# Reordering the first three steps of a fused attention and mixture-of-experts kernel

**Trace summary.** How to read it: one execution, slowest core, us unless ns; L and a number is a source line. 1 busy time by engine, 2 the same in 40 slices (tenths; PEclk the granted TensorE clock), 3 DMA queues, 4 the chain that set the end, 5 groups by cost and what they waited for, 6 DMA issues and landing times.

```text
span 646.7 us, 10883 instructions
## 1 busy us (share of the span) xinstructions
PE 580.8 (90%) x3590; PEld 465.7 (72%) x3590; DVE 363.6 (56%) x769; ACT 202.4 (31%) x365; POOL 304.6 (47%) x314
## 2 busy tenths in 40 slices
PE   5795799999999999999997897459999999999991
PEld 4573688788778787787784675348888888888870
DVE  4786474865965855757646479114444444444441
ACT  3323051351441431522415452013333333333330
POOL 1325084094283481570651558424555555555532
PEclk9798799999999999999999899879999999999996
DMA  7800020423302302200652221932222222222200
GB/s 268 299 2 6 28 98 26 63 77 46 116 4 66 100 0 66 99 2 33 239 197 90 94 74 26 297 95 53 81 82 75 78 80 74 74 77 86 76 29 21
DMA packets 41348, 54.92 MB, mean 85 GB/s; under 512 B 10720, under 2 KB 33760, under 8 KB 41152
## 3 DMA queue, kind: packets, MB, share of 16 engines
q1 hardware_dynamic: 30336, 33.86, 16.8%
q0 software_dynamic: 6176, 15.66, 7.9%
q10 hardware_dynamic: 4784, 4.72, 2.2%
HBM read 36.47 MB, written 18.15 MB: 84 GB/s over the span
## 4 chain that ended last, share of the span: by engine, by line
PE 77%; issue 10%; DVE 5%; POOL 3%; DMA 2%; ACT 1%; SPq 0%; POOLq 0%; DVEq 0%; ACTq 0%
PE duo L1264 42%; PE duo L1557 10%; PE duo L1426 7%; PE duo L1300 4%; PE duo L1452 4%; PE duo L1321 3%; PE duo L1567 2%; PE duo L1527 1%; DMA bias_g<-L_attn_b_g 1%; PE duo L1419 1%; PE duo L1368 1%; PE duo L1355 1%; DVE hot L1056 1%; DMA xz<-xz_d,seat 1%; POOL seat_d L787 1%
## 5 line engine op out<-in xcount | busy, mean ns | idle before, releaser
L1264 PE MATMUL duo<-w_gu_hi,xsT 128*128 x312 | 108.4, 409 | 2.4 <-issue 2.4
L1264 PE MATMUL duo<-x1T,wsgu 128*128 128x512 f32 x384 | 94.7, 398 | 1.5 <-DVE hT L948 1.5
L1264 PEld LDWEIGHTS duo<-x1T,wsgu 128*128 128x128 f32 x384 | 71.5, 190 | 17.7 <-DVE hT L948 1.9
L1222 DVE SCALAR_TENSOR_TENSOR eh<-duo,seat,e_act 128x512 f32<-128x512 f32 x39 | 29.3, 751 | 87.3 <-PE duo L1264 87.3
L1557 PE MATMUL duo<-w_dn,ehT 128*128 x312 | 74.0, 380 | 2.1 <-ACT ehT L709 1.6
L728 POOL TENSOR_TENSOR turned<-turned,swapped 128x1024 f32<-128x1024 f32 x16 | 38.3, 2415 | 74.2 <-DVE swapped L888 74.2
L1264 PEld LDWEIGHTS duo<-w_gu_hi,xsT 128*128 128x128 f32 x312 | 59.3, 190 | 15.0 <-issue 3.0
L828 POOL DMA_INDIRECT out_rows<-of,seat x39 | 40.1, 1029 | 63.4 <-DVE of L1241 63.4
L1557 PEld LDWEIGHTS duo<-w_dn,ehT 128*128 128x128 f32 x312 | 56.3, 190 | 8.7 <-issue 2.6
L1264 PE MATMUL duo<-w_gu,xsT 128*128 x156 | 61.2, 392 | 0.0
L530 ACT ACTIVATE sims<-duo 128x256 f32<-128x256 f32 x64 | 21.2, 381 | 114.4 <-PE duo L1300 114.4
(11 more groups left out here) (137 smaller groups left out, 984.5 us busy)
## 6 DMA issues: line engine op xcount, KB each, us to landing
w_gu<-L_ffn_gate_up_proj SPq DMA_DIRECT2D x8, 1024.0 KB, 9.2
x_in<-x_t SPq DMA_DIRECT2D x8, 512.0 KB, 5.9
x_res<-L_attn_x SPq DMA_DIRECT2D x8, 512.0 KB, 4.2
xz_d<-zs SPq DMA_DIRECT2D x8, 512.0 KB, 4.9
x_d<-x SPq DMA_DIRECT2D x7, 512.0 KB, 5.0
xz_d<-x SPq DMA_DIRECT2D x7, 512.0 KB, 5.6
w_dn<-L_ffn_down_proj ACTq DMA_DIRECT2D x7, 512.0 KB, 7.6
rot<-rotation SPq DMA_DIRECT2D x1, 1024.0 KB, 8.6
```

Of the source, the lines that this page charges most:

```text
L1222: nc.vector.scalar_tensor_tensor(out=eh[:, :], in0=duo[s % 2][:, 1, :], scalar=f32(seat[:, s, :])[:, 2:3], in1=e_act[:, :], op0=ALU.mult, ...
L1264: last = mm(out_, left(a, k), right(b, k), start=start and k == 0 and n == 0, stop=stop and k == kt - 1 and n == len(PASSES) - 1)
```

**Starting point.**

| | before |
|---|---|
| median of 3 runs | 647.68 us (647.41 to 649.87) |
| the profiled execution's own time, its span | 648.98 us, 646.7 us |
| PE busy | 580.8 us, 90% |
| DVE busy | 363.6 us, 56% |
| ACT busy | 202.4 us, 31% |
| POOL busy | 304.6 us, 47% |
| chain that ended last | PE 77%, issue 10%, DVE 5%, POOL 3%, DMA 2% |
| mean granted TensorE clock | 0.963 of full |

**Task.**

```python
# x: 16 sequences x 256 tokens x 256 features, 8 heads of 32
q, k, v, g = (x @ w + b for each of the four projections)
q, k = theta_shift(q), theta_shift(k)          # rotary: x*cos + i(x)*sin
sim  = (q @ k.T / sqrt(32)) * decay_mask       # causal, no softmax
ret  = sim @ v                                 # then normalised by head: mean, variance
attn = (silu(g) * (ret_normed * gn_weight + gn_bias)) @ w_o + b_o
x1   = layernorm(x + attn)
shared = silu(x1 @ shared_gate_w) * (x1 @ shared_up_w) @ shared_down_w
routed = the one expert of 8 with the highest router logit, on x1 * sigmoid(logit)
out  = layernorm(x1 + shared + routed)
```

**Modification.** Start: the three-pass projections of pair 0 begin as soon as the high parts are there, and wait for the low parts only ahead of the passes that read them. On DVE the first product goes ahead of the low part of the gate weights, the low part of the v weights ahead of the first swap, and the v bias ahead of the second swap. The low part of the second x is made on POOL, between its two `turn` additions, and no longer on DVE.

Step 1: `group_norm(0)`, which writes the first y, stands between masks 1 and 2 of pair 1 and no longer behind all masks and two low parts. PE does `v_project(2)` between the transposes of y and the output product of pair 0, and DVE adds its bias there.

Step 2: the q and k projections of pair 2 use `duo[2]` for the first two and `duo[3]` for the others, each of the latter after one half of the output sum of pair 0. On DVE the layer norm's statistics and moments go ahead of all four products. PE does the transposes of x1 ahead of those of ret, ACT likewise its copies of them.

```diff
@@ q_k_bank
             if t == 0:
                 return duo[3 - s // 2][:, s % 2, :]
+            if t == 2:
+                return duo[2 + s // 2][:, s % 2, :]
             return duo[3][:, s % 2, :]
@@ ACT, steps
-                    squared(a)
+                    if t != 2:
+                        squared(a)
                 if has(f):
                     x1_hi(f)
+                    if t == 2:
+                        squared(a)
@@ POOL
+            def second_x_lo():
+                for k in range(KT):
+                    pool.wait_ge(sig.xT_hi, KT + k + 1)
+                    nc.gpsimd.tensor_tensor(xT_of(1)[:, 1, k, :], x_in[:, k, :], f32(xT_of(1)[:, 0, k, :]), ALU.subtract)\
+                        .then_inc(sig.xT_lo, 1)
...
                     turn(t, 0)
+                    if t == 0:
+                        second_x_lo()
                     turn(t, 1)
@@ DVE, start
+            dve.wait_ge(sig.first_in, 16 * 3)
+            products(0, 0)
             dve.wait_ge(sig.wg_in, 16)
             rest_of_vg(3, slice(D, 2 * D))
-            dve.wait_ge(sig.first_in, 16 * 3)
-            products(0, 0)
...
             products(0, 1)
+            rest_of_vg(4, slice(0, D))
             swap(0, 0)
-            rest_of_vg(4, slice(0, D))
             products(0, 2)
             products(0, 3)
+            v_biased(0)
             swap(0, 1)
-            v_biased(0)
-            x_lo(1)
@@ DVE, steps
                 if t == 2:
+                    statistics(f)
+                    moments(f)
                     products(t, 0)
-                    statistics(f)
                     products(t, 1)
-                    moments(f)
...
-                    v_biased(t)
+                    if t != 2:
+                        v_biased(t)
                 if t == 1:
                     variance(a)
-                    for n in range(4):
-                        masked(t, n)
-                    later_weights_lo()
+                    masked(t, 0)
+                    masked(t, 1)
+                    group_norm(a)
+                    masked(t, 2)
+                    masked(t, 3)
...
                 if t == 1:
-                    group_norm(a)
+                    later_weights_lo()
                 if has(a) and t < PAIRS:
                     gated(a)
+                if t == 1:
+                    v_biased(t + 1)
@@ PE, project
+                if t == 0:
+
+                    pe.wait_ge(sig.xT_hi, KT)
+                    pe.wait_ge(sig.w_hi, g + 1)
+                    for n, (a, b) in enumerate(PASSES):
+                        if n == 1:
+                            pe.wait_ge(sig.xT_lo, KT)
+                        if n == 2:
+                            pe.wait_ge(sig.w_lo, g + 1)
+                        for k in range(KT):
+                            last = mm(q_k_bank(t, s), wqk[:, side, a, k, P * g:P * (g + 1)], xT_of(t)[:, b, k, :],
+                                      start=n + k == 0, stop=n == len(PASSES) - 1 and k == KT - 1)
+                    last.then_inc(sig.qk_ps, 1)
+                    return
                 pe.wait_ge(sig.xT_lo, KT * (t + 1))
-                if t == 0:
-                    pe.wait_ge(sig.w_lo, g + 1)
+                if t == 2:
+
+                    pe.wait_ge(sig.retT_ok, 2 * t)
+                    if s > 1:
+                        pe.wait_ge(sig.z_ok, s - 1)
@@ PE, steps
-                if has(t):
+                if has(t) and t != 2:
                     v_project(t)
+                if t == 2:
+                    x1_transposes(f)
                 if has(a):
                     ret_transposes(a)
-                if has(f) and t <= PAIRS:
+                if has(f) and 2 < t <= PAIRS:
                     x1_transposes(f)
...
                 if has(a) and t < PAIRS:
                     y_transposes(a)
+                if t == 1:
+                    v_project(t + 1)
```

More of the change, by code:

```diff
@@ L1330, in v_project @@
                 else:
+                    pe.wait_ge(sig.xT_lo, KT * (t + 1))
                     pe.wait_ge(sig.s_diag, 8 * t)
@@ L1365, in x1_transposes @@
                     pe.wait_ge(sig.retT_ok, 2 * (f + 2))
+                    if f == 0:
+                        pe.wait_ge(sig.prod_ok, 4 * 2 + 2)
                 for k in range(KT):
```

**Effect.** Change in run time: -2.4%.

The changed kernel takes 631.33 us (median of 4 runs, 630.86 to 632.38) against 647.54 us before (4 runs, 647.36 to 649.87), measured beside it. The ratio is 0.9757 with a 95% interval of 0.9726 to 0.9789: 16.2 us less, nearly twice the 8.6 us forecast. The profiled spans differ by 16.5 us (646.7 against 630.2).

A forecast was written before the change was run, and what follows sets the result against it. The prediction took TensorE to bound the kernel nearly everywhere after 75 us, with waits on DVE and ACT before. Its terms, 2.3 for the start and 6.3 for steps 1 and 2, sum to 8.6 us: 639.0 us, range 636.0 to 643.0.

The forecast's parts named there:

- Where the change acts, and that it is faster: Acts only ahead of 75 us, while the pipeline fills; faster by over 0.5%, chance 0.89.
- The start: Second-pair projections: low part of second x on POOL ends near 23.8 us, so PE starts some 2.3 us earlier.
- From the last values to the router: Steps 1 and 2: 28.3 us falls to about 21.5, 6.8 saved, less about 0.5 for the clock.
- The four single terms: Steps 1 and 2: waits of 3.83 and 2.40 us, output product 5.69 against 3.62, about 1.2 of DVE waits.
- The forward count of 21.5 us: Last values (60.8 us) to the router, counted as about 21.5 us where it had been 28.3.
- the 0.5 us held back for a clock that stays low: Steps 1 and 2: about 0.5 us taken off the 6.8 saved, for a low clock over the transposes.
- The layer norm of pair 0 still comes in time: With projections in two double banks, saving about 1.2 us of waits for DVE, pair 0's layer norm stays in time.
- The rest is dense on PE and should keep the gain: Nearly everywhere after 75 us TensorE bounds the kernel, so the 8.6 us gained ahead should be kept.

The follow-up runs named there:

- shifted by 2.75 us: Changed kernel with 12 more matmuls on PE, results unread, ahead of step 3's similarities: 634.82 us against 647.94 for the kernel before, ratio 0.9801.

**Why the prediction was right in its direction and wrong in its size.**

The main cause of the outcome is the stretch from the last values of pair 1 to the first router, 28.33 us before and 19.00 after: 6.29 us of PE's idle time are gone, and the same matmuls take 3.04 us less, because PE no longer stands still for 3.83 and 2.40 us, after which its granted clock was low (0.64 of full from 60 to 70 us, where they lie). With the first y put back behind the masks and the two low parts alone, the stretch took 24.98 us; with v_project of pair 2 put back into step 2 alone, 23.20; with step 2 put back alone, 21.02. With PE only kept busy in the old order by 18 matmuls that nobody reads, 25.43: 2.90 us from the clock alone.

- *Where the change acts, and that it is faster.* Right. The steady steps are unchanged (251.51 and 251.49 us), and the time fell by 16.2 us.
- *The start: PE begins the second pair 2.3 us earlier and step 1 shifts by as much.* The mechanism was right, the term too small: PE began at 23.03 and no longer 26.56 us (3.53), and the last values ended 4.33 us earlier. POOL was taken to end its first addition at 21.2 us, as in the kernel before, and x's low part at 23.8; they ended at 20.51 and 22.97. The addition began 0.36 us sooner and took 2.40 us and not 2.76: before, a subtraction of DVE ran beside it (18.29 to 18.96 us), and now none did. With the old start alone put back, the last values ended at 59.63 us; in four profiles with the new start and the same code up to there they ended at 55.16 to 56.50, so this term is 3.1 to 4.5 us, and one trace doesn't size it more closely.
- *From the last values to the router 28.3 us, counted forward as about 21.5, less 0.5 for the clock: 6.3 saved.* This is the step that failed most: 9.33 us were saved. The four single terms that were named before it (3.83 and 2.40 us of waits, about 2.1 of the output product, 1.2 of waits for DVE) add to 9.5, and the rows bore them out; the transposes' 0.9 us was left out. The forward count of 21.5 us took the place of that sum without naming its own terms; it is 3.7 us more than the 17.84 that PE was busy in the stretch, so it took PE to wait about that long, and 1.16 us of waits came. The output product started 3.93 us after the last values, because the transposes ran at the full clock (1.09 us) and v_project covered the wait but for 0.03 us. And the 0.5 us held back for a clock that stays low was not needed: the clock was 1.00.
- *The layer norm of pair 0 still comes in time.* Nearly: PE waits 0.83 us for it, ahead of x1's transposes, and 0.30 us for the products.
- *The rest is dense on PE and should keep the gain.* It kept it and added 2.80 us between the first similarities of pair 7 and the steady expert slots, where no line was changed. The same code took 97.58 to 101.27 us in eight profiles of eight kernels, 98.01 with the old order and filled waits, and 99.08 instead of 98.16 when the changed kernel was only shifted by 2.75 us. So no run shows it to be the merit of an edit. Of the 2.80 us, 1.57 are clock: after the same wait of 2.3 us the router product of step 8 and the shared expert's behind it took 4.32 us together and not 5.89. But with the old start put back that pair of products was fast as well and the stretch took 101.04 us, 2.26 us of its extra 2.88 in one wait for the first gathered rows (12.68 us against 10.42). What sets that wait stays open.

The sum of the measured terms, 4.33 + 9.33 + 0.02 + 2.80 + 0.01, is 16.5 us. Without the late stretch's share it is 13.7 us, 5.1 more than forecast.

How much of the start's gain is POOL's subtraction, how much the order on DVE and how much PE's earlier first projections (6.79 us, before 7.86) was not separated.

**What to carry to other kernels.**

A wait of PE of a few microseconds can be paid twice, once idle and once in the slower matmuls behind it: take both from rows, and look for work that has its data to put into the wait. When single terms and a forward count disagree by a third, find the disagreement before settling on the smaller, and compare variants stage by stage, since an untouched later stage here differed by up to 3.7 us between kernels.

**What the runs showed of the hardware.**

Filling waits with useless matmuls made the kernel before faster: 18 more of them, 6.2 us less. In the profiles 2.90 us of it lie in their own stretch and 2.95 in the late one, whose length differed by as much between other kernels with the same code.

Two subtractions of the same size, one on DVE and one on POOL, got in each other's way when they met, and one waited for the whole of the other. The subtractions of the expert weights on DVE in the changed kernel (ns: least/median/most):

```profile
L999 DVE TENSOR_TENSOR w_gu<-w_gu,w_gu_hi x6: 2280/2282/2292, 133.4 to 386.6; 128x2048 fp32r<-128x2048 f32 x6
```

The timeline of the kernel with step 2 put back, in its late stretch (from the first similarities of pair 7 to the steady expert slots):

```profile
389.00 6.97 DVE L994 TENSOR_TENSOR w_gu<-w_gu,w_gu_hi 128x2048 fp32r<-128x2048 f32 x1
389.25 4.57 POOL L771 TENSOR_TENSOR w_gu<-w_gu,w_gu_hi 128x2048 fp32r<-128x2048 f32 x1
```

6.97 us is about 4.57 + 2.28: DVE, recorded as starting 0.25 us earlier, waited out POOL's whole instruction. PE waited 2.95 us for the hidden layer that DVE makes next; all the same this kernel had the shortest late stretch, 97.58 us. In two more kernels one such subtraction took 6.92 and 7.02 us, and their late stretches were 98.01 and 99.60 us, so the collision is not what makes that stretch long. In these three kernels PE then waited 3.3 to 4.1 us for the first gathered rows, and 9.8 to 12.7 us in the other five.
